# Film constants and norm moved into the front stage, the feed-forward's first weights loaded one stage earlier, and the feed-forward cut into quarters

### What is the reference?

```python
c_t = jnp.einsum('btg,bgd->btd', attn_mean, V)
x = layernorm(x_text, g_norm_in, b_norm_in)
scale_in, shift_in = jnp.split(c_t @ W_film_in + b_film_in, 2, axis=-1)
x = x * (1.0 + mod_gate * scale_in) + mod_gate * shift_in
y = s4d(x, log_dt, A_re, A_im, C_re, C_im, D_skip)
scale_out, shift_out = jnp.split(c_t @ W_film_out + b_film_out, 2, axis=-1)
y = y * (1.0 + mod_gate * scale_out) + mod_gate * shift_out
xt = x_text + y
h = layernorm(xt, g_ffn, b_ffn)
h = jax.nn.gelu(h @ W1 + b1, approximate=False) @ W2 + b2
xt = xt + h
return layernorm(xt, g_norm_out, b_norm_out)
```

### Which lines change?

The film stage's constants are loaded during the front stage's loop, and the front stage's end scales them and measures the norm. The search's arrays (and some of its neighbours) are laid in the memory of W1 and of the feed-forward's rows, which the film stage then fills with W1, the rows, b1 and x. The feed-forward goes through four quarters of two batches (200 columns). Each quarter makes its inner product with two result banks, then its second product with W2 as the stationary operand, whose result has the features on the partitions; it is copied to `YT` and transposed back in the next quarter, after that quarter's inner product.

```diff
 # front stage
-        RK = c.sb("RK", [128, 2, H0, J])
+        room = G.W1[:].rearrange("p k n -> p (k n)")
+        space = room[:, 0:2 * H0 * J]
+        RK = space.rearrange("p (i h j) -> p i h j", i=2, h=H0)
...
+            for dst, n in ((G.gain, "g_in"), (G.shift, "b_in"), (G.mg, "mod_gate")):
+                sp.dma_start(dst[:], row_bcast(I[n], T)).then_inc(s_fc, 16)
...
             diagonals(B - 1)
+            dve.wait_ge(s_fc, 160)
+            ts(G.bf[:, 0, :], G.bf[:, 0, :], G.mg[:, 0:1], 1.0, ALU.mult, ALU.add).then_inc(*VM.done("b0"))
...
+            norm_measure(dve, "", VM, AMN, G.N, st, G.fmv, G.frs)
...
             copy_weights(B - 1)
+            norm_scalar(act, "", VM, AMN, G.fmv, G.frs, G.eps)
             copy_context(B - 1)
 # film stage
-            sp.dma_start(gain[:], row_bcast(I["g_in"], T)).then_inc(s_k, 16)
...
+            sp.dma_start(G.W1[:], I["W1"].rearrange("(k p) n -> p k n", p=128)).then_inc(G.s_w1, 16)
+            for i, n in enumerate(("g_ffn", "b_ffn", "g_out", "b_out", "b2")):
+                sp.dma_start(G.rows[0:T, i, :], row_bcast(I[n], T)).then_inc(G.s_rows, 16)
+            sp.dma_start(G.b1[:], I["b1"]).then_inc(G.s_rows, 16)
+            sp.dma_start(G.X[:], I["x"].rearrange("b t d -> t b d")).then_inc(G.s_rows, 16)
...
-            dve.wait_ge(s_k, 176)
-            norm_measure(dve, "", V, A, G.N, st, mv, rs)
...
 # feed-forward
+    NQ, QB = 4, B // 4
+    QT = QB * T
...
-        HT = c.sb("HT", [128, KF, NTOK])
+        HT, YT = c.sb("HT", [128, KF, QT]), c.sb("YT", [128, KD, QT])
         pt = c.ps("pt", [128, 2, 512])
-        ph = c.ps("ph", [128, 4, 512])
+        ph = c.ps("ph", [128, 2, 512])
         py = c.ps("py", [128, 2, 512])
+        pb = c.ps("pb", [128, 2, 512])
...
 # ScalarE
+            for t in turns_in(0, None):
+                copy_turn(t)
+            for q in quarters:
+                for f in range(KF):
+                    act.wait_ge(*PH(f"h{q}_{f}"))
+                    act.activation(HT[:, f, :], ph[:, f % 2, 0:QT], ACT.Gelu, bias=b1[:, f:f + 1]).then_inc(*AH.done(f"h{q}_{f}"))
+                    for t in turns_in(q, f):
+                        copy_turn(t)
+                roots = [(pre, b) for b in range(QB * (q - 1), QB * q) for pre in "on"] if q else []
+                for m in range(KD):
+                    if roots:
+                        root(*roots[m])
+                    copy_second(q, m)
...
 # TensorE
+            def turn_back(q):
+                pe.wait_ge(*AY(f"y{q}_{KD - 1}"))
+                for u in range(QB):
+                    b = QB * q + u
+                    if b >= 2:
+                        pe.wait_ge(*V(f"y{b - 2}"))
+                    for m in range(KD):
+                        ins = pe.transpose(pb[0:T, b % 2, m * 128:(m + 1) * 128], YT[:, m, u * T:(u + 1) * T], G.ident[:])
+                    ins.then_inc(*PB.done(f"b{b}"))
...
+            for q in quarters:
+                pe.wait_ge(*AT(turned(("in", QB * q + QB - 1))))
                 for f in range(KF):
+                    if f >= 2:
+                        pe.wait_ge(*AH(f"h{q}_{f - 2}"))
+                    elif q:
+                        pe.wait_ge(*AH(f"h{q - 1}_{f + KF - 2}"))
+                    for k in range(KD):
+                        ins = pe.matmul(ph[:, f % 2, 0:QT], W1[:, k, f * 128:(f + 1) * 128], G.XT[:, k, q * QT:(q + 1) * QT],
+                                        start=k == 0, stop=k == KD - 1)
+                    ins.then_inc(*PH.done(f"h{q}_{f}"))
+                    for t in turns_in(q, f):
+                        turn(t)
+                if q:
+                    turn_back(q - 1)
+                else:
+                    pe.wait_ge(s_w2, 16)
+                pe.wait_ge(*AH(f"h{q}_{KF - 1}"))
+                for m in range(KD):
...
+                    for f in range(KF):
+                        ins = pe.matmul(py[:, m % 2, 0:QT], W2[:, f, m * 128:(m + 1) * 128], HT[:, f, :],
+                                        start=f == 0, stop=f == KF - 1)
+                    ins.then_inc(*PY.done(f"y{q}_{m}"))
+            turn(late[0])
+            turn(late[1])
+            turn_back(NQ - 1)
+            for t in late[2:]:
+                turn(t)
```

More of the change, by code:

```diff
@@ L188, in stage_front @@
         logdt, dt = c.sb("logdt", [128, ND]), c.sb("dt", [128, ND])
-        RK = c.sb("RK", [128, 2, H0, J])
+        room = G.W1[:].rearrange("p k n -> p (k n)")
+        space = room[:, 0:2 * H0 * J]
+        RK = space.rearrange("p (i h j) -> p i h j", i=2, h=H0)
         R, KEPT = RK[0:T, 0], RK[0:T, 1]
-        space = RK[:].rearrange("p i h j -> p (i h j)")
+        CT = room[:, 2 * H0 * J:(2 * H0 + KC) * J].rearrange("p (k j) -> p k j", k=KC)
+        QTb = room[:, (2 * H0 + KC) * J:(2 * H0 + KC) * J + T]
+        beside = G.rows[:].rearrange("p i d -> p (i d)")
+        CR = beside[:, 0:KJ * DC].rearrange("p (k c) -> p k c", k=KJ)
+        M = beside[0:T, KJ * DC:KJ * DC + H0 * TOPK].rearrange("p (h k) -> p h k", h=H0)
+        ME = beside[0:T, KJ * DC + H0 * TOPK:KJ * DC + (H0 + 2) * TOPK].rearrange("p (h k) -> p h k", h=2)
         parts = [space[:, i * ND * NS:(i + 1) * ND * NS].rearrange("p (t n) -> p t n", t=ND) for i in range(17)]
@@ L212, in stage_front @@
         Wq, Wk = c.sb("Wq", [128, KD, 128]), c.sb("Wk", [128, KC, 128])
-        QT, QTb = c.sb("QT", [128, NTOK]), c.sb("QTb", [128, T])
-        CT, CR = c.sb("CT", [128, KC, J]), c.sb("CR", [128, KJ, DC])
+        QT = c.sb("QT", [128, NTOK])
         KT = c.sb("KT", [128, J])
         S = c.sb("S", [T, H0, J])
-        M = c.sb("M", [T, H0, TOPK])
-        ME = c.sb("ME", [T, 2, TOPK])
         nmx, Zs, rz = c.sb("nmx", [T, H0]), c.sb("Zs", [T, H0]), c.sb("rz", [T, H0])
@@ L253, in stage_front @@
         VX, AXN = Steps(c.sem("norm"), norm_vec_names("")), Steps(c.sem("norm_root"), ["std"])
+        s_fc = c.sem("film_consts_in")
+        VM, AMN = Steps(c.sem("second_norm"), ["b0", "b1", "b2", "b3"] + measure_names("")), Steps(c.sem("second_norm_root"), ["std"])
         heads, pairs, rounds = range(H0), ((0, 1), (2, 3)), range(TOPK // 8)
@@ L317, in _ @@
             sp.wait_ge(s_z, 32)
+            for dst, n in ((G.gain, "g_in"), (G.shift, "b_in"), (G.mg, "mod_gate")):
+                sp.dma_start(dst[:], row_bcast(I[n], T)).then_inc(s_fc, 16)
+            for i, n in ((0, "bf_in"), (2, "bf_out")):
+                sp.dma_start(G.bf[:, i:i + 2, :].rearrange("p a d -> p (a d)"), row_bcast(I[n], T)).then_inc(s_fc, 16)
+            for dst, n in zip(G.F + G.Gm, ("Fc", "Fs", "Gc", "Gn", "Gs")):
+                sp.dma_start(dst[:], I[n]).then_inc(s_fc, 16)
             with sp.Fori(1, B - 1) as b:
@@ L527, in _ @@
             diagonals(B - 1)
+            dve.wait_ge(s_fc, 160)
+            ts(G.bf[:, 0, :], G.bf[:, 0, :], G.mg[:, 0:1], 1.0, ALU.mult, ALU.add).then_inc(*VM.done("b0"))
+            ts(G.bf[:, 1, :], G.bf[:, 1, :], G.mg[:, 0:1], None, ALU.mult).then_inc(*VM.done("b1"))
+            ts(G.bf[:, 2, :], G.bf[:, 2, :], G.mg[:, 0:1], 1.0, ALU.mult, ALU.add).then_inc(*VM.done("b2"))
+            ts(G.bf[:, 3, :], G.bf[:, 3, :], G.mg[:, 0:1], None, ALU.mult).then_inc(*VM.done("b3"))
+            norm_measure(dve, "", VM, AMN, G.N, st, G.fmv, G.frs)
         @block.scalar
@@ L803, in stage_film_conv @@
         c = Core(nc, ctx, "film")
[L804 to L807, removed]
+        st, mv, rs = c.sb("st", [T, B, 6]), G.fmv, G.frs
+        gain, shift, bf, mg = G.gain, G.shift, G.bf, G.mg
         X1 = c.sb("X1", [T, B, D])
         U = c.sb("U", [T, 2, D])
-        F = [c.sb(n, [T, NFREQ]) for n in ("Fc", "Fs")]
-        Gm = [c.sb(n, [NFREQ, T]) for n in ("Gc", "Gn", "Gs")]
+        F, Gm = G.F, G.Gm
         PR = c.sb("PR", [NFREQ, 2, 4, D])
@@ L817, in stage_film_conv @@
         film_banks = (pf, pc)
-        s_k = c.sem("consts_in")
-        V = Steps(c.sem("vector"), measure_names("") + ["b0", "b1", "b2", "b3", "b4"]
-                  + [f"{n}{b}" for b in range(B) for n in ("scaled", "shifted", "u", "x", "y", "z")]
+        V = Steps(c.sem("vector"), [f"{n}{b}" for b in range(B) for n in ("scaled", "shifted", "u", "x", "y", "z")]
                   + [f"{n}{b}" for b in range(B) for n in ("p0", "p1", "p2", "p3", "ou", "ox", "oy", "oz", "ystats", "ymean")])
-        A = Steps(c.sem("scalar"), ["std", "ystd"])
+        A = Steps(c.sem("scalar"), ["ystd"])
         P = Steps(c.sem("tensor"), [f"f{b}" for b in range(B)]
@@ L829, in _ @@
         def _(sp):
-            sp.dma_start(gain[:], row_bcast(I["g_in"], T)).then_inc(s_k, 16)
[L831 to L837, removed]
+            sp.dma_start(G.W1[:], I["W1"].rearrange("(k p) n -> p k n", p=128)).then_inc(G.s_w1, 16)
[3 more added lines that the diff above has]
+            sp.dma_start(G.X[:], I["x"].rearrange("b t d -> t b d")).then_inc(G.s_rows, 16)
         @block.gpsimd
         def _(pool):
-            pool.wait_ge(*V("b4"))
             for b in range(B):
@@ L896, in _ @@
```

(121 more changed lines are left out.)

### What did one profiled run look like?

The page is one execution under the profiler, slowest core; times in us unless marked ns, Lnnn a source line. Parts: engine busy times, 40 slices in busy tenths (PEclk is TensorE's granted clock), DMA queues, the critical chain, the costliest instruction groups (busy, mean ns, idle before and its releaser), DMA issues. The chain is left out here.

```text
span 2089.7 us, 22541 instructions
## 1 busy us (share of the span) xinstructions
PE 1695.6 (81%) x7620; PEld 1179.3 (56%) x7621; DVE 738.9 (35%) x1590; ACT 495.3 (24%) x1085; POOL 243.0 (12%) x278
## 2 busy tenths in 40 slices
PE   4588788757959999399994999899837988988892
PEld 2477666642325533277762444465535778987882
DVE  7975799918550043200002545324340000000002
ACT  2233544400002200022221333335412112122210
POOL 1002434302010000100001000122120000000003
PEclk9556988758978999599997999869957999999996
DMA  6400322120030100399962200000065235455503
GB/s 180 148 22 11 105 70 87 53 59 0 0 146 35 64 16 0 126 373 305 322 228 73 93 15 15 28 1 0 1 215 207 108 120 191 167 195 194 195 18 111
DMA packets 91435, 224.56 MB, mean 107 GB/s; under 512 B 11176, under 2 KB 24888, under 8 KB 82593
## 3 DMA queue, kind: packets, MB, share of 16 engines
q1 hardware_dynamic: 84129, 204.33, 28.0%
q0 software_dynamic: 7168, 18.45, 2.8%
HBM read 198.99 MB, written 23.76 MB: 107 GB/s over the span
## 5 line engine op out<-in xcount | busy, mean ns | idle before, releaser
L1692 PE MATMUL pair_ph<-g_XT,slot_W 128*128 128x240 f32 (+6 forms) x1024 | 200.4, 362 | 44.3 <-issue 42.7
L1692 PEld LDWEIGHTS pair_ph<-g_XT,slot_W 128*128 128x128 f32 x1024 | 186.4, 205 | 57.8 <-issue 47.3
L1701 PE MATMUL pair_py<-g_NY,slot_W 128*128 128x240 f32 (+6 forms) x1024 | 182.1, 340 | 4.3 <-ACT g_NY L1647 3.2
L1701 PEld LDWEIGHTS pair_py<-g_NY,slot_W 128*128 128x128 f32 x1024 | 171.5, 190 | 14.9 <-ACT g_NY L1647 5.2
L1611 DVE TENSOR_SCALAR g_NY<-pair_py,pair_b2e 128x240 f32<-128x240 f32 (+6 forms) x32 | 13.9, 434 | 410.4 <-PE pair_py L1701 410.4
L1428 PEld LDWEIGHTS ffn_ph<-g_XT,slot_W 128*128 128x128 f32 x1024 | 118.1, 195 | 4.2 <-issue 4.2
L1428 PE MATMUL ffn_ph<-g_XT,slot_W 128*128 128x125 f32 x1024 | 118.2, 278 | 0.4 <-ACT g_XT L1382 0.4
L1447 PE MATMUL ffn_py<-slot_W,g_XT 128*125 128x512 f32 x256 | 111.8, 595 | 0.6 <-issue 0.5
L1051 PE MATMUL mlp_py<-slot_W,mlp_HT 128*100 128x512 f32 x256 | 111.1, 592 | 0.7 <-ACT mlp_HT L1015 0.7
L1359 DVE TENSOR_TENSOR ffn_Y<-ffn_py,ffn_b2r 125x512 f32<-125x512 f32 x8 | 5.5, 692 | 248.7 <-PE ffn_py L1447 191.2
L1647 ACT ACTIVATE g_NY<-pair_ph,pair_b1e 128x240 f32<-128x240 f32 (+6 forms) x128 | 55.6, 434 | 151.9 <-PE pair_ph L1692 151.9
(11 more groups left out here) (353 smaller groups left out, 2581.8 us busy)
## 6 DMA issues: line engine op xcount, KB each, us to landing
slot_W<-in_e_w_dram SPq DMA_DIRECT2D x32, 4096.0 KB, 22.9
front_CT<-in_ctxT_dram SPq DMA_DIRECT2D x8, 1083.0 KB, 9.6
slot_W<-in_W_dram SPq DMA_DIRECT2D x2, 4096.0 KB, 21.8
front_CR<-in_ctx_dram SPq DMA_DIRECT2D x8, 960.0 KB
rows<-front_RK SPq DMA_DIRECT2D x1, 6400.0 KB
pair_XE<-rows SPq DMA_DIRECT2D x8, 768.0 KB, 4.5
results<-pair_Y POOLq DMA_DIRECT2D x8, 768.0 KB, 4.1
front_Wf<-in_Wf_dram SPq DMA_DIRECT2D x8, 512.0 KB, 3.4
```

The lines of the kernel that those rows point to most:

```text
L1692: ins = pe.matmul(ph[:, f % 4, 0:w], W1[:, k, f * 128:(f + 1) * 128], XET[:, k, 0:w], start=k == 0, stop=k == KD - 1)
L1701: ins = pe.matmul(py[:, m % 2, 0:w], W2[:, f, m * 128:(m + 1) * 128], HT[:, f, 0:w], start=f == 0, stop=f == KF - 1)
```

### How fast was the old version?

| what | value |
|---|---|
| median of 3 runs | 2089.47 us (2084.93 to 2091.45) |
| the profiled execution's own time | 2091.4 us |
| its span | 2089.7 us |
| TensorE busy | 1695.6 us, 81% of the span |
| VectorE busy | 738.9 us, 35% |
| ScalarE busy | 495.3 us, 24% |
| inner product of the feed-forward, L1035 | 256 matmuls, 88.9 us busy |
| second product of the feed-forward, L1051 | 256 matmuls, 111.1 us busy |
| film products, L906 | 96 matmuls, 48.1 us busy, 28.0 us idle before them |

### What was predicted before the run?

The prediction took two stretches, the film stage's and feed-forward's starts, as bound by waits rather than work. With the second product's saving, 30 + 24 + 24 - 9 - 7 = 62 us less gave 2027 us, range 2010 to 2045.

### Did it help?

The kernel now needs 3.2% less time.

The changed kernel takes 2023.28 us (median of 4 runs, 2021.57 to 2024.46) against 2090.46 us before: ratio 0.968, 95% interval 0.966 to 0.9699, that is 67 us less. The profiled execution took 2023.2 us, its span is 2021.4 us. Ratios compare fast runs alone; of the seven runs of the kernel before that stood beside the experiments, one took 5404.35 us and is left out.

The account below looks back on a forecast made before the run.

Parts of the forecast that it names:

- The film stage, forecast 30 us: Film loop: constants and norm done under the front stage's last matmuls, last film row near 486 instead of 516 us.
- The start of the feed-forward, forecast 24 us: Feed-forward start: rows and W1 resident, two batches to turn, first product about 6 us after 603, 24 us less.
- The second product, forecast 24 us: Feed-forward's second product: W2 stationary, 512 matmuls of 200 columns at the same pace, 87 us instead of 111.
- The costs, forecast 9 us between the groups and 7 us in the tail: Feed-forward: returns by transpose, GELU waits and turns cost about 9 us; two batches behind the last product about 7 more.
- The rival that would have made the change worthless, 1 us of stall on each of 64 groups: Inner products: two result banks stall each group, 64 us back, about 2092 us; slower was given 0.02.

### Why was the prediction right, and which terms were off?

The forecast was 2027 us, a gain of 62 us; the change gave 67 us (2090.46 to 2023.28). The main cause is waiting at the starts of two stages: in the traces these two stretches became 53.9 us shorter, 45.3 us of it time in which TensorE was not busy. After it comes a second product that streams fewer columns (23.8 us less busy time).

- **The film stage, forecast 30 us.** VectorE had waited 46.19 us for the film constants and x, while TensorE, after two film products, stood idle for 27.25 us. With the constants loaded and the norm measured under the front stage's last matmuls, the film loop takes 47.0 us instead of 77.3: 30.3 us. The idle time is 27.25 us of it; most of the rest is the product right behind it, which had taken 8.07 us at a granted clock of 0.64, where 5.15 us at 1.00 is the pace of the others. With those loads, x and the norm alone put back in the film stage the kernel took 2055.12 us, 31.8 us more, and TensorE stood still for 30.80 us there. The step held, in its place and in its size. One thing stays open: the wait of the kernel before ended with x, the last load in the queue, and its film stage reads no x (the norm reads `G.N`, and the x loaded there is first read in the feed-forward). What the old film stage gains if it only stops waiting for x was not run.
- **The start of the feed-forward, forecast 24 us.** The first inner product came 30.0 us after the film stage and now comes 6.4 us after it: 23.6 us, of which 18.1 us is time in which TensorE was not busy; the rest is six batches' turns (a turn transposes a batch, 0.93 us each here) that now run between the groups. Two things make that up, and both were measured. With the weights and rows loaded late again, but two batches to turn, it came 20.5 us after the film stage and the kernel took 2035.58 us, 12.3 us more. With early weights but all eight batches to turn it came 20.3 us after it. So neither the early load nor the short start suffices: without the first, W1 ends the wait; without the second, VectorE does, at 2.33 us a batch. The Trainium skill, "GPSIMD Engine Reference", section "Specifications", says that GpSimd shares its SBUF interfaces with VectorE and contends with VectorE instructions that have two SBUF inputs. The trace agrees for one of the two steps of a batch: the step that scales and shifts took 0.75 us on the first batch, before GpSimd's additions began, and 1.64 us beside them. The other step, which starts just before each addition, stayed at 0.74 us.
- **The second product, forecast 24 us.** With W2 as the stationary operand it streams 512 times 200 columns instead of 256 times 512 (in records of the profile, of which each float32 matmul leaves two), at the same 0.85 ns a column (21.73 us for 128 matmuls after, 13.9 us for 32 before). Its four quarters take 21.8 us each. With the old operands put back into the quarters the four took 27.7 us each and the kernel 2042.91 us, 19.6 us more: the 24 us of streaming less the four returns by transpose, about 0.9 us each. The clock is no explanation: it was 0.97 and 1.00 in the two products before and 0.99 over both after. By the Trainium skill, "TensorE: Matmul & The Clock Gate", section "LDWEIGHTS (loading the stationary operand)", a weight load's time goes with its columns, 107 ns for 128 by its formula, an estimate. The trace differs, and the measurement decides: its load records of 128 columns last 190 ns, longer than the 170 ns between the records that stream 200 columns. The loads stayed hidden all the same, as the pace of 0.85 ns a column shows.
- **The costs, forecast 9 us between the groups and 7 us in the tail.** The first was the mis-sized term. The products as a whole came out 20.0 us shorter where 24 - 9 = 15 was forecast: with 23.8 us saved in the second product, the turns, returns and waits between the groups cost about 4 us, not 9, and the waits among them are 0.26 us and less. The tail is 7.9 us longer, near the forecast: the last two batches' norms follow each other behind the last product instead of one. The forecast's size for it was the 6.45 us that TensorE waited before, which it called VectorE's chain; the second wait measured 5.79 us, and a second transposition and the last quarter's return make up the rest.
- **The rival that would have made the change worthless, 1 us of stall on each of 64 groups.** It did not occur: a GELU of 200 columns takes 0.43 us, the next group 1.35 us, and ScalarE was idle 0.93 us before most of them. Two banks suffice.

The film stage put back costs 31.8 us. With the whole feed-forward of before, but early weights, the kernel took 2046.89 us, so the quarters are worth 23.6 us. Of the 67.2 us that leaves 11.8 us for loading the rows and W1 early. This is a remainder and not a measurement: the early load alone was not run with the old feed-forward, and the runs of each of these kernels spread over 7 to 10 us. It is near the 10.34 us that VectorE had waited for the rows.

The last 8 us of the trace's difference, behind the feed-forward, are not shown to be the change's. From the first expert product to the end of the span it was 1196.1 us in the changed kernel and 1204.1 before, but 1203.2, 1204.7, 1201.5 and 1206.4 us in the four kernels with one part undone, whose program there is the same as the changed kernel's. The first film product likewise started at 435.8 to 438.3 us in those four, at 438.8 before and at 442.9 in the changed kernel. The forecast put these stretches and the convolution at nothing. In the traces they net 2.2 us saved (4.2 and 1.5 lost, 7.9 saved), and that they nearly cancel is luck; the stretches that it did forecast come to 66 us, 4 above its 62, most of it from the mis-sized cost between the groups.

### What carries over to other kernels?

Where a stage begins with a wait for small constants and a measurement of data that are long there, look at the end of the stage before: if the engine that would do it is idle there, both can be had for nothing, as long as memory can be found for the constants; here the three kernels that kept the early norm, with another part undone, reached the first film product no later than the kernel before did. And look whether the stage reads all that it waits for. A big weight load and a long preparation that run side by side hide each other; taking away one shows the other, so remove both, and price each alone before counting the sum. When the result's tokens fill only 100 of 128 partitions, turning the product so that features fill all 128 and tokens are streamed saves the missing share (here 22% of the columns), and the price is a transposition back, here 0.9 us for each of four quarters.

### What did the runs show of the hardware that was not expected?

- The same 4096 KB load of W1 landed after 12.7 us when it was issued first at the film stage's start, with the rows and x behind it. It landed after 17.5 us when it was issued at the feed-forward's start behind the six small row loads, with W2's load of equal size right behind it; that W2 landed after 28.0 us, and in the changed kernel, issued alone, after 14.3 us. With the film constants and x ahead of it W1 took 25.6 us. What the loads ahead cost it and what the one behind was not separated. The page of before has only the median of W1 and W2, 21.8 us, and that was the wrong size for a load that is issued first. The views of DMA issues (KB each, median us to landing), first of the changed kernel, then of the one with W1, the rows and b1 loaded at the start of the feed-forward:

```profile
slot0a_W<-in_W_dram SPq DMA_DIRECT2D x1, 4096.0 KB, 12.7
slot_W<-in_W_dram SPq DMA_DIRECT2D x1, 4096.0 KB, 14.3
```

```profile
slot0a_W<-in_W_dram SPq DMA_DIRECT2D x1, 4096.0 KB, 17.5
slot_W<-in_W_dram SPq DMA_DIRECT2D x1, 4096.0 KB, 28.0
```

- The first group of matmuls after an idle stretch is longer in every trace, but not always by as much: the first film product took 7.88 us in the changed kernel, 6.86 us with the film constants loaded in the film stage, and 5.31 us is the pace of those that follow. The granted clock goes with it: 0.67 over the first, 0.78 over the second, 1.00 over those that follow. In the 6.42 us ahead of the inner product the granted clock was 0.50, the lower of the two levels, 1.2 GHz; over the products it was 0.99.
